# Squares of an RMS norm added over eight pairs of tiles by GpSimd, in place of eight sums on TensorE

**Trace summary.** How to read it: one execution, slowest core, us unless ns; L and a number is a source line. 1 busy time by engine, 2 the same in 40 slices (tenths; PEclk the granted TensorE clock), 3 DMA queues, 4 the chain that set the end, 5 groups by cost and what they waited for, 6 DMA issues and landing times.

```text
span 158.5 us, 2197 instructions; the slowest of 8 cores (151.3 to 158.5 us)
## 1 busy us (share of the span) xinstructions
PE 117.1 (74%) x776; PEld 72.9 (46%) x786; DVE 122.6 (77%) x223; ACT 99.9 (63%) x146; POOL 23.6 (15%) x31
## 2 busy tenths in 40 slices
PE   0003799995593378897789898559699999999980
PEld 0002359974242033222223332339499688789630
DVE  0503658966594997999998799789999959978961
ACT  3006918869296725796687746699999997652100
POOL 3530000000382910260000002200000000000140
PEclk9999999999967555569969999759999999999999
DMA  4898999847788807069990000000000000000003
GB/s 114 106 92 261 272 234 250 177 133 152 119 175 284 134 2 132 2 92 168 184 212 10 4 0 0 0 0 0 2 4 0 0 4 0 2 4 0 0 0 103
DMA packets 7560, 13.58 MB, mean 86 GB/s; under 512 B 933, under 2 KB 3300, under 8 KB 7294
## 3 DMA queue, kind: packets, MB, share of 16 engines
q0 software_dynamic: 3264, 6.29, 25.3%
q1 hardware_dynamic: 4286, 7.16, 16.6%
HBM read 18.49 MB, written 1.19 MB: 124 GB/s over the span
## 4 chain that ended last, share of the span: by engine, by line
PE 45%; DMA 17%; DVE 15%; ACT 10%; SPq 5%; issue 5%; POOL 1%; ACTq 0%; DVEq 0%
PE ps L694 17%; DMA ctx_s<-in_ctxT 10%; PE ps L788 7%; PE ps L895 6%; DMA kst<-k_dram 4%; PE ps L776 3%; DMA k_dram<-kstage 3%; PE ps L687 3%; PE ps L882 3%; ACT big L369 3%; PE ps L755 3%; ACT qs L341 2%; DVE mrow L584 2%; SPq L226 2%; ACT qg L344 2%
## 5 line engine op out<-in xcount | busy, mean ns | idle before, releaser
L332 ACT ACTIVATE qa<-w_ffn 128x1024 bf16<-128x1024 bf16 x24 | 25.4, 1066 | 14.4 <-DMA w_ffn<-in_w_all 14.4
L341 ACT ACTIVATE qs<-ps 128x1024 bf16<-128x1024 f32 x24 | 24.8, 1032 | 9.5 <-PE ps L687 9.5
L687 PE MATMUL ps<-qa,block 128*128 128x512 bf16 x38 | 15.0, 461 | 18.3 <-ACT qa L332 14.3
L344 ACT ACTIVATE qg<-w_ffn 128x1024 bf16<-128x1024 bf16 x24 | 25.6, 1068 | 0.0
L694 PE MATMUL ps<-ctx_s,w_ffn 128*128 128x200 f16 x256 | 24.4, 255 | 0.2 <-DVE big L642 0.2
L694 PEld LDWEIGHTS ps<-ctx_s,w_ffn 128*128 128x128 bf16 x256 | 23.0, 101 | 2.3 <-issue 1.0
L755 PE MATMUL ps<-kst,qst 101*100 101x361 f16 x32 | 10.7, 460 | 9.7 <-DVE mx L577 3.6
L577 DVE TENSOR_REDUCE mx<-ps 100x2 f32<-100x722 f32 x16 | 13.8, 902 | 5.2 <-PE ps L755 5.1
L487 DVE TENSOR_TENSOR qd<-qa,qs 128x1024 bf16<-128x1024 bf16 x24 | 16.4, 682 | 0.0
L491 DVE TENSOR_TENSOR qd<-qd,qs 128x1024 bf16<-128x1024 bf16 x24 | 16.3, 681 | 0.0
L460 DVE TENSOR_TENSOR qd<-qd,w_ffn 128x1024 bf16<-128x1024 bf16 x24 | 16.3, 680 | 0.0
(11 more groups left out here) (67 smaller groups left out, 155.9 us busy)
## 6 DMA issues: line engine op xcount, KB each, us to landing
w_ffn<-in_w_all POOLq DMA_DIRECT2D x12, 512.0 KB, 11.8
ctx_s<-in_ctxT SPq DMA_DIRECT2D x2, 722.0 KB, 13.4
wq_s<-in_wq SPq DMA_DIRECT2D x1, 1024.0 KB, 18.2
wo_s<-in_wo SPq DMA_DIRECT2D x1, 1024.0 KB, 8.8
qst<-q_dram SPq DMA_DIRECT2D x6, 100.0 KB, 4.1
kst<-k_dram SPq DMA_DIRECT2D x6, 90.2 KB, 4.6
xs<-in_x SPq DMA_DIRECT2D x2, 200.0 KB
q_dram<-qstage SPq DMA_DIRECT2D x2, 200.0 KB, 3.5
```

Of the source, the lines that this page charges most:

```text
L332: A(qa[:, u % RING, :], w_ffn[:, u, :], ACT.Abs, scale=2.0).then_inc(abs_done, 1)
L341: A(qs[:, u % RING, :], ps_scale, ACT.Copy).then_inc(scale_done, 1)
L344: A(qg[:, u % RING, :], w_ffn[:, u, :], ACT.Sign).then_inc(sign_done, 1)
L687: last = nc.tensor.matmul(ps[:, e, :], block64[:, :], qa[:, u % RING, e * 512:(e + 1) * 512], start=True, stop=True)
```

**Timings so far.**

| what | before |
|---|---|
| time, median of 3 runs | 158.8 us (158.22 to 159.32) |
| span of the profiled execution, slowest core | 158.5 us |
| spans of the eight cores | 151.3 to 158.5 us |
| TensorE busy | 117.1 us (74%), 776 instructions |
| VectorE busy | 122.6 us (77%), 223 instructions |
| ScalarE busy | 99.9 us (63%), 146 instructions |
| GpSimd busy | 23.6 us (15%), 31 instructions |

**Computes.**

```python
x = x + xattn(layernorm(x), ctx, ctx, mask, Wq, Wk, Wv, Wo)      # x: (16, 100, 512)
z = layernorm(x)
wq_gu, wq_p = ternary_quant(w_gate_up), ternary_quant(w_proj)    # groups of 64, in bf16
gate, up = split(einsum('bsd,hd->bsh', z, wq_gu))                # 2048 hidden values each
h = silu(gate) * up
hn = h * rsqrt(mean(h * h, axis=-1) + eps)                       # the RMS norm
x = x + einsum('bsh,dh->bsd', hn, wq_p)
```

**Change tried.** ScalarE writes the squares of the first pair into a new tile, sqa, and those of later pairs into one of two buffers. GpSimd adds each of these to sqa. TensorE sums sqa over partitions once, ahead of the last projection step. ScalarE's buffers now wait for GpSimd's additions, and VectorE's mean square for the one sum.

```diff
+        sqa = room[:, (KC + 7) * TOK:(KC + 9) * TOK]
...
             rstd_of(2)
             rstd_of(3)
+            def add_squares(j):
+                pool.wait_ge(sq_done, j + 1)
+                if j > 1:
+                    pool.wait_ge(sq_added, j - 1)
+                nc.gpsimd.tensor_tensor(sqa, sqa, sqb[:, j % 2, :], ALU.add).then_inc(sq_added, 1)
+            for j in range(1, PAIRS):
+                add_squares(j)
             pool.wait_ge(msq_done, 1)
...
             def square(j):
-                if j >= 2:
-                    act.wait_ge(rms_ps, j - 1)
-                A(sqb[:, j % 2, :], h32[:, 2 * j:2 * j + 2, :].rearrange("p m n -> p (m n)"), ACT.Square
-                  ).then_inc(sq_done, 1)
+                if j >= 3:
+                    act.wait_ge(sq_added, j - 2)
+                A(sqb[:, j % 2, :] if j else sqa, h32[:, 2 * j:2 * j + 2, :].rearrange("p m n -> p (m n)"),
+                  ACT.Square).then_inc(sq_done, 1)
...
-            dve.wait_ge(rms_ps, PAIRS)
+            dve.wait_ge(rms_ps, 1)
             V.tensor_scalar(msq[0:SQ, :], ps_sums, 1.0 / HID, RMS_EPS * HS * HS, ALU.mult, ALU.add
                             ).then_inc(msq_done, 1)
...
-            def square_sums(j):
-                pe.wait_ge(sq_done, j + 1)
+            def square_sums():
+                pe.wait_ge(sq_added, PAIRS - 1)
                 for mm in range(2):
                     for b in range(B):
                         last = nc.tensor.matmul(ps_sums[:, b:b + 1],
-                                                sqb[:, j % 2, mm * TOK + b * SQ:mm * TOK + (b + 1) * SQ],
-                                                onesf[:, 0:1], start=(j + mm + b == 0),
-                                                stop=(j == PAIRS - 1 and mm == 1 and b == B - 1))
+                                                sqa[:, mm * TOK + b * SQ:mm * TOK + (b + 1) * SQ],
+                                                onesf[:, 0:1], start=(mm + b == 0),
+                                                stop=(mm == 1 and b == B - 1))
                 last.then_inc(rms_ps, 1)
...
                 quant_to(ffn_target(j, 1) + 1)
-                if j:
-                    square_sums(j - 1)
                 if j > PROJ_LAG:
                     down(j - PROJ_LAG - 1)
-            square_sums(PAIRS - 1)
             for j in range(PAIRS - PROJ_LAG - 1, PAIRS):
+                if j == PAIRS - 1:
+                    square_sums()
                 down(j)
```

More of the change, by code:

```diff
@@ L181, in xattn_ffn @@
             "kept_done signed_done less_done w_early w_ready")
-        gu_ps, sil_done, h_done, sq_done, rms_ps, msq_done, rinv_done = many(
-            "gu_ps sil_done h_done sq_done rms_ps msq_done rinv_done")
+        gu_ps, sil_done, h_done, sq_done, sq_added, rms_ps, msq_done, rinv_done = many(
+            "gu_ps sil_done h_done sq_done sq_added rms_ps msq_done rinv_done")
         hh_done, hl_done, proj_ps, y_done = many("hh_done hl_done proj_ps y_done")
```

**Estimate beforehand.** The prediction took TensorE to set the last stage's pace by a little, with VectorE almost full. It summed 158.8 + 2.85 (later sums) + 2.5 (additions) = 164.2 us, lowered to 163.8 us, range 160.6 to 166.4.

**Outcome.** New time over old: 1.0433, so slower.

With the change the kernel takes 165.95 us (median of 4 runs, 164.38 to 167.37) where it took 158.71 us beside it: a ratio of 1.0433, 95% interval 1.0372 to 1.0494. It is slower. The ratio is of runs in the faster of the chip's two states alone (one run, of 167.37 us, fell in the slower), so it is not quite that of the two medians. The profiled execution spans 162.4 us, on core 6.

The account below looks back on a forecast made before the run.

Parts of the forecast that it names:

- TensorE gets rid of 5.5 us of sums, and at most VectorE's 3.6 us of idle time can come back: Last stage: seven of eight sum groups leave TensorE, 5.5 us; VectorE's 3.6 us of idle time caps the gain.
- Each addition stops VectorE for an estimated 0.82 us, and 2.5 us of that stay: Last stage: seven GpSimd additions keep VectorE from SBUF, 5.7 us against 3.6 us idle; 2.5 us later, between 2.1 and 3.9.
- The sums behind the next-to-last down-projection cost 2.85 us, wholly on the path that sets the end: Kernel's end: VectorE waits in order for sums after the 16 products; its last steps and the last products begin 2.85 us later.
- The last products take what they took before: Kernel's end: unstated assumption that the last product groups keep their duration; the sum held no term for TensorE's clock.
- The other side: no hold on VectorE, its 3.6 us of idle time back, and 158.0 us: Last stage: additions do not delay VectorE, 3.6 us return, the end costs 2.85 us: 158.0 us; no separate chance given.
- 0.4 us off the first: Last stage: total lowered from 164.2 to 163.8 us in case some GpSimd additions fall into VectorE's waits.

**Why the prediction was right in its direction and range, and wrong in two of its terms.**

The kernel became slower mainly at its very end, and not in the eight pairs of tiles. From the moment when the next-to-last weight unit is ready to the last product it took 4.47 us before and 10.25 us after; up to that moment, the change cost only 0.93 us. Two causes make up the 5.8 us. The sums over partitions now stand behind the next-to-last down-projection, and VectorE's last quantizing steps wait for them in order: 2.75 us, measured with only the last group of sums moved there in the kernel before. And TensorE stands idle so long in that stage that its last products run at the lower of its two clock levels: 3.0 us, which came back when products that nobody reads kept TensorE busy in its waits. What speaks for this split is that the end took 7.21 us at the full clock in both of these runs, of which one had GpSimd's additions and the other had none. The 0.93 us ahead of the end is what is left of 3.09 us for whole additions, against additions of one column, after the 2.16 us that TensorE's relief gave. In all the traces show 6.6 us, and the medians of the runs 7.2 us.

- *TensorE gets rid of 5.5 us of sums, and at most VectorE's 3.6 us of idle time can come back.* Held. With GpSimd's additions cut to one column, the next-to-last unit was ready 2.16 us earlier than before the change.
- *Each addition stops VectorE for an estimated 0.82 us, and 2.5 us of that stay.* The mechanism held; the size of the term did not. A VectorE instruction of which both inputs lie in SBUF took 1.51 us in place of 0.68 us where it met an addition, 0.83 us more. But only five of the seven additions met one on the profiled core; the other two ran beside an instruction that reads PSUM and cost 0.30 us each, in the instruction behind it. So the seven lengthened VectorE's instructions by 4.7 us and not 5.7 us. And VectorE's idle time was filled almost wholly, from 3.7 us of waits for the SiLU down to 0.3 us, where the forecast let a part of it stand. The net loss was 0.93 us, so this term was 1.6 us too large.
- *The sums behind the next-to-last down-projection cost 2.85 us, wholly on the path that sets the end.* Held, as far as the order goes. With the kernel before left as it was, and only its last group of sums moved there, the end took 2.75 us longer on the two cores that kept the full clock. The kernel took 163.15 against 158.82 us, 4.3 us more, because on the other six cores the move also cost up to 1.7 us of lower clock.
- *The last products take what they took before.* This was never said, but the sum put the clock at nothing and so left each group of eight products at the 1.93 us of the full clock. Here the prediction failed. TensorE was idle for 3.57 us ahead of the next-to-last group and 2.68 us ahead of the last one on the profiled core; the granted clock was then 0.58 and 0.56, and the groups took 3.25 and 3.32 us. With products that nobody reads put into these waits, both groups took 1.93 us at most on all cores and the kernel 163.33 in place of 165.95 us. Before the change TensorE had waited 0.55 us ahead of the last group, and its clock was 1.00 there.
- *The other side: no hold on VectorE, its 3.6 us of idle time back, and 158.0 us.* Taking most of the hold away did not lead there. With additions of one column 2.16 us came back, and the kernel still took 162.44 us, as the longer end stayed whole (10.46 us).

The two errors have opposite signs, 1.6 us too much for the additions and 3.0 us too little for the clock, and the forecast had taken 0.4 us off the first again. That 165.95 us lies inside the range, 2.15 us above 163.8 us, is therefore in part luck: with the additions at their measured 0.93 us and the clock still left out, the same sum would have given 162.6 us, 3.4 us too little. The Trainium skill's page "TensorE: Matmul & The Clock Gate" (What's actually happening) says that a gate sets TensorE's clock by how busy the engine has been of late, with a full and a half level. The trace agrees: the eight products took 1.93 us or up to 3.65 us, nearly twice as long.

**What to carry to other kernels.**

Before work is taken off an engine, two prices should be asked for beside its own time: what its new place makes others wait for, since an engine's list is kept in order, and whether the old engine falls idle long enough to lose its clock. A reduction whose result an engine needs in the middle of its list should end before that engine comes to it, or be waited for further down the list. GpSimd was no free helper here beside a VectorE that runs instructions on SBUF without a pause: each held the other up, and seven additions cost 3.1 us.

**What the runs showed of the hardware.**

GpSimd and VectorE kept each other from working. The Trainium skill's page "SBUF — State Buffer" (SBUF: two separate sides) has them share a pair of ports under an exclusive lock, which whichever of the two starts first holds for its whole instruction, where VectorE's has two inputs in SBUF and GpSimd's reads SBUF. The trace agrees for VectorE, which took 1.51 us in place of 0.68 us for such an instruction that met an addition. For GpSimd the wait was longer than one instruction: an addition of 128x1 took 2.80 us beside a run of back-to-back VectorE instructions, and 0.39 us at its shortest.

The lower clock did not come on every core from the same wait. With only the last group of sums moved, TensorE waited 2.7 us ahead of the last products; six cores then took 3.28 to 3.65 us for them, and two 1.93 us. With the whole change four cores waited 3.28 us ahead of the next-to-last group; three of them took 3.22 to 3.36 us for it, and one 1.93 us. What tells these cores apart was not tried.
